# Another order in the first steps of a routed projection kernel: bias rows first, the third pair loaded in halves and turned on TensorE

### What does this kernel compute?

```python
W = weights[condition]                              # 64 of 16 matrices, 128 x 128
h = einsum('bct,bcd->bdt', x, W)                    # 64 x 128 x 2048
flat = h.reshape(64 * 128, 2048)
logits = einsum('th,eh->te', flat, router_weight) + router_bias   # 8192 x 64
scores = softmax(logits)
topk_w, topk_idx = top_k(scores, 8)
w_sum = topk_w.sum(-1)                              # per token
w_dense = scatter of topk_w to 64 columns
out = x + (flat * w_sum + w_dense @ expert_bias).reshape(x.shape)
```

### What does the change do?

In the beginning the loads are issued in another order: pairs 0, 1 and 2 come in halves of 1024 columns, the router's bias and the experts' bias rows are issued between the halves of pair 1, and pair 2's loads are issued once the experts' rows have landed. `EARLY` is 3 in place of 2, so that TensorE turns all of pair 2, the second load of it into `x_turn` falls away, and GpSimd casts the high part of its weights. TensorE, ScalarE and VectorE execute pair 0's softmax at other slots of the second step; GpSimd casts the experts' rows ahead of pair 1's weights, subtracts the low part of half of the rows between pieces of `x_lo`, and VectorE subtracts the other half. The four transposes ahead in the third step become two slots in which the projection goes first. The body of the loop is the same.

```diff
@@ -44,7 +44,7 @@
 XRING = 8
 WRING = 8
 UNROLL = 4
-EARLY = 2
+EARLY = 3
 TURNED = 1
 
 
...
@@ -243,33 +242,41 @@
                 sp.dma_start(w_sb[:, place, :], weights[bass.ds(s, 1), :, :].rearrange("a c d -> c (a d)")
                              ).then_inc(w_loaded[place], 16)
 
-            def load_first(r, cols, landed):
-                sp.dma_start(x_sb[:, r, cols], x[r, :, cols]).then_inc(landed[r], 16)
-
-            sp.dma_start(router_sb[:, 0:HALF], router_weight[:, 0:HALF]).then_inc(router_loaded[0], 16)
-            load_first(0, slice(0, PIECE), first_loaded)
-            load_first(1, slice(0, PIECE), first_loaded)
+            def load_half(o, r, h):
+                b = 2 * o + r
+                cols = slice(h * HALF, (h + 1) * HALF)
+                landed = x_loaded[b] if h else first_loaded[b]
+                sp.dma_start(x_sb[:, b, cols], x[b, :, cols]).then_inc(landed, 16)
+
+            def load_router(h):
+                cols = slice(h * HALF, (h + 1) * HALF)
+                sp.dma_start(router_sb[:, cols], router_weight[:, cols]).then_inc(router_loaded[h], 16)
+
+            load_router(0)
+            for r in range(2):
+                load_half(0, r, 0)
             sp.dma_start(cond_sb[:, :], condition).then_inc(cond_loaded, 16)
-            for r in range(2):
-                load_first(r, slice(PIECE, HALF), second_loaded)
-            sp.dma_start(router_sb[:, HALF:T], router_weight[:, HALF:T]).then_inc(router_loaded[1], 16)
-            for r in range(2):
-                load_first(r, slice(HALF, T), x_loaded)
+            load_router(1)
+            for r in range(2):
+                load_half(0, r, 1)
             sp.wait_ge(cond_loaded, 16)
             for r in range(2):
                 load_weights(0, 0, r)
             for r in range(2):
-                load(0, 1, r)
+                load_half(1, r, 0)
+            sp.dma_start(bias_sb[:, :], router_bias.to_broadcast([P, E])).then_inc(bias_loaded, 16)
+            for r in range(2):
+                sp.dma_start(expert_sb[r * E:(r + 1) * E, :], expert_bias).then_inc(expert_loaded, 16)
+            for r in range(2):
+                load_half(1, r, 1)
             for r in range(2):
                 load_weights(0, 1, r)
-            sp.dma_start(bias_sb[:, :], router_bias.to_broadcast([P, E])).then_inc(bias_loaded, 16)
-            for r in range(2):
-                sp.dma_start(expert_sb[r * E:(r + 1) * E, :], expert_bias).then_inc(expert_loaded, 16)
-            for r in range(2):
-                load(0, 2, r)
+            sp.wait_ge(expert_loaded, 32)
+            for h in range(2):
+                for r in range(2):
+                    load_half(2, r, h)
             for r in range(2):
                 load_weights(0, 2, r)
-            load_turned(0, 2)
             sp.wait_ge(router_in_ps, 2)
             for r in range(2):
                 load(0, 3, r)
@@ -306,9 +313,9 @@
                 r, n = v % 2, v // 2
                 if n == TURNED and not early(m, o):
                     return
-                if first(m, o) and n < PH:
-                    pe.wait_ge((first_loaded, second_loaded)[n][r], 16)
-                if n == (PH if first(m, o) else 0):
+                if early(m, o) and n == 0:
+                    pe.wait_ge(first_loaded[2 * o + r], 16)
+                if n == (PH if early(m, o) else 0):
                     pe.wait_ge(x_loaded[(2 * o + r) % XRING], loads(m, o, r))
 
                 wait(pe, xt_lo_ready, SLOTS * (4 * m + o) + v - 3)
@@ -383,9 +390,10 @@
                 pe.matmul(acc, w[:, 1, :], x_hi[:, r, cols], start=False, stop=False)
                 if v == 0:
                     pe.wait_ge(kept_t_ready, 4 * m + o + 1)
-                if first(m, o) and v == 0:
-                    pe.wait_ge(expert_ready, PH)
-                    pe.wait_ge(expert_rest_ready, PH)
+                if first(m, o) and v < PH:
+                    pe.wait_ge(expert_low_ready, v + 1)
+                elif first(m, o) and v < PIECES:
+                    pe.wait_ge(expert_rest_ready, v - PH + 1)
                 pe.matmul(acc, kept_t_hi[:, o % 2, r, :], expert_hl[:, cols], start=False, stop=False)
                 pe.matmul(acc, kept_t_lo[:, o % 2, r, :], expert_hl[:, cols],
                           start=False, stop=True).then_inc(p_ready, 1)
@@ -409,29 +417,33 @@
             def step(m, j, new, mid, old):
                 i = UNROLL + j
                 for v in range(SLOTS):
-                    if new and i == 2 and v < 4:
-                        if v == 0:
-                            for ahead in range(4):
-                                transposes(m, i, ahead)
-                    elif new:
+                    if i == 1 and v == 0:
+                        route(m, 0, PIECES - 1)
+                    if new and (i != 2 or v >= 2):
                         transposes(m, i, v)
-                    if mid and v == (6 if i == 1 else 7):
+                    if mid and v == 7 and i != 1:
                         turn_kept(m, i - 1)
                     if old:
                         project(m, i - 2, v)
                     if mid and v == 3:
                         score(m, i - 1)
+                    if i == 2 and v == 1:
+                        transposes(m, i, v)
                     if mid and v == 1:
                         turn_z(m, i - 1)
 
-                    if mid and v == 0:
+                    if mid and v == 0 and i != 1:
                         route(m, i - 1, PIECES - 1)
+                    if i == 2 and v == 0:
+                        transposes(m, i, v)
                     if new and v in ((2, 4, 6) if old else (3, 5, 7)):
-                        if i == 0 and v == 3:
-                            turn_router(1)
                         if i == 0 and v in (3, 7):
                             pe.wait_ge(router_ready, 1 + v // 7)
                         route(m, i, v // 2 - 1)
+                    if i == 0 and v == 3:
+                        turn_router(1)
+                    if i == 1 and v == 5:
+                        turn_kept(m, 0)
 
             steps(pe, step)
 
@@ -519,13 +531,17 @@
                             w_high(m, i, r)
                     if i == 0 and v == 4:
                         router_high(1)
-                    if mid and v == (0 if i == 1 else 1):
+                    if mid and v == (0 if i in (1, 2) else 1):
                         zt_copy(m, i - 1)
-                    if i == 1 and v == 7:
-                        kept_high(m, 0)
                     if new:
                         xt_high(m, i, v)
-                    if mid and v == (4 if i == 1 else 6):
+                    if i == 1 and v == 4:
+                        x_high(m, 0, 0, 0)
+                        norm(m, 0)
+                        kept_high(m, 0)
+                    if i == 1 and v == 5:
+                        x_high(m, 0, 0, 1)
+                    if mid and v == 6 and i != 1:
                         norm(m, i - 1)
                     if mid and v == 7 and i != 1:
                         kept_high(m, i - 1)
@@ -533,7 +549,7 @@
 
                     if old and v in (0, 2):
                         x_high(m, i - 2, 1, v // 2)
-                    if mid and v in (5, 6):
+                    if mid and v in (5, 6) and i != 1:
                         x_high(m, i - 1, 0, v - 5)
                     if mid and v == (3 if i == 1 else 4):
                         exponentials(m, i - 1)
@@ -554,7 +570,7 @@
                 r = v % 2
                 i = 4 * m + o
                 if v == 2 * TURNED:
-                    dve.wait_ge(x_turn_loaded[o % 2], 16 * GROUPS * (2 * m + o // 2))
+                    dve.wait_ge(x_turn_loaded[o % 2], 16 * GROUPS * (2 * m + o // 2 - (o + 1) % 2))
                 wait(dve, xt_lo_ready, SLOTS * i + v - 3)
                 dve.transpose(xt_ps[v % 4][:, :].rearrange("p (q g c) -> p q g c", g=GROUPS, c=32),
                               x_turn[:, o % 2, r, :, :].rearrange("p g (c q) -> p q g c", c=32)
@@ -628,7 +644,7 @@
                 cols = slice(n * PIECE, (n + 1) * PIECE)
                 dve.wait_ge(expert_hi_ready, PIECES)
                 dve.tensor_tensor(expert_hl[E:2 * E, cols], expert_sb[E:2 * E, cols],
-                                  expert_hl[E:2 * E, cols].bitcast(F32), ALU.subtract).then_inc(expert_rest_ready, 1)
+                                  expert_hl[E:2 * E, cols].bitcast(F32), ALU.subtract).then_inc(expert_low_ready, 1)
 
             router_low(0)
 
@@ -638,30 +654,40 @@
 
                     if i == 0 and v == 4:
                         router_low(1)
-                    if mid and v == (3 if i == 1 else 4):
+                    if i == 1 and v == 0:
+                        z_sum(m, 0)
+                    if i == 1 and v == 1:
+                        dve.wait_ge(bias_loaded, 16)
+                        add_bias(m, 0)
+                        dve.wait_ge(logits_ready, 1)
```

(86 more changed lines are left out.)

### What did one profiled run look like?

How to read it: one execution, slowest core, us unless ns; L and a number is a source line. 1 busy time by engine, 2 the same in 40 slices (tenths; PEclk the granted TensorE clock), 3 DMA queues, 4 the chain that set the end, 5 groups by cost and what they waited for, 6 DMA issues and landing times.

```text
span 554.8 us, 12629 instructions
## 1 busy us (share of the span) xinstructions
PE 541.2 (98%) x3360; PEld 476.0 (86%) x3360; DVE 470.8 (85%) x1056; ACT 366.0 (66%) x831; POOL 358.3 (65%) x336
## 2 busy tenths in 40 slices
PE   5889999999999999999999999999999999999997
PEld 4878888888888888888888888888888888888875
DVE  2588889988889898889898888998888998888965
ACT  3467666677666667666667766667767667766661
POOL 0396665776665676665677666677566577566575
PEclk9989999999999999999999999999999999999999
DMA  8987899888899888889888889888889888889336
GB/s 234 310 212 237 301 323 297 268 311 276 300 302 314 266 293 289 294 293 331 270 281 291 300 275 344 274 272 310 273 291 334 285 282 290 275 295 321 151 152 227
DMA packets 61778, 155.96 MB, mean 281 GB/s; under 512 B 5314, under 2 KB 44226, under 8 KB 45634
## 3 DMA queue, kind: packets, MB, share of 16 engines
q1 hardware_dynamic: 61762, 155.77, 84.6%
HBM read 88.64 MB, written 67.11 MB: 281 GB/s over the span
## 4 chain that ended last, share of the span: by engine, by line
PE 91%; DMA 3%; SPq 3%; DVE 1%; issue 1%; ACT 0%; ACTq 0%
PE zt_ps L333 20%; PE xt_ps L321 14%; PE p_ps L389 11%; PE p_ps L381 10%; PE p_ps L383 10%; PE p_ps L382 10%; PE p_ps L390 10%; DMA x_turn<-x 3%; PE scores_ps L356 2%; PE scores_ps L365 1%; PE scores_ps L347 1%; SPq L234 1%; DMA cond_sb<-itok_B 1%; SPq L242 1%; SPq L243 0%
## 5 line engine op out<-in xcount | busy, mean ns | idle before, releaser
L699 POOL TENSOR_TENSOR x_lo<-x_sb,x_hi 128x512 fp32r<-128x512 f32 x256 | 325.0, 1297 | 168.6 <-ACT x_hi L459 168.6
L549 DVE TENSOR_TENSOR xt_lo<-xt_ps,xt_hi 128x512 fp32r<-128x512 f32 x256 | 175.0, 685 | 63.8 <-ACT xt_hi L451 61.3
L451 ACT CAST xt_hi<-xt_ps 128x512 fp32r<-128x512 f32 x256 | 148.3, 583 | 105.5 <-PE xt_ps L321 86.9
L615 DVE SCALAR_TENSOR_TENSOR out_sb<-p_ps,w_sum,x_sb 128x512 f32<-128x512 f32 x256 | 188.9, 738 | 5.7 <-PE p_ps L390 5.6
L459 ACT CAST x_hi<-x_sb 128x1024 fp32r<-128x1024 f32 x128 | 134.2, 1049 | 0.5 <-PE p_ps L390 0.5
L333 PE MATMUL zt_ps<-xt_hi,router_hl 128*128 128x256 f32 x512 | 129.5, 285 | 0.1
L333 PE MATMUL zt_ps<-xt_lo,router_hl 128*128 128x256 f32 x512 | 129.1, 284 | 0.0
L321 PE MATMUL xt_ps<-ident,x_sb 128*128 128x128 f32 x784 | 119.6, 277 | 1.2 <-DMA x_sb<-x 1.1
L381 PE MATMUL p_ps<-x_hi,w_hl 128*128 128x512 f32 x256 | 118.5, 463 | 0.0
L333 PEld LDWEIGHTS zt_ps<-xt_hi,router_hl 128*128 128x128 f32 x512 | 97.9, 191 | 6.9 <-DVE xt_lo L549 0.8
L321 PEld LDWEIGHTS xt_ps<-ident,x_sb 128*128 128x128 f32 x784 | 95.0, 146 | 10.1 <-DMA x_sb<-x 2.0
(11 more groups left out here) (40 smaller groups left out, 371.4 us busy)
## 6 DMA issues: line engine op xcount, KB each, us to landing
out<-out_sb SPq DMA_DIRECT2D x63, 1024.0 KB, 5.0
x_sb<-x SPq DMA_DIRECT2D x62, 1024.0 KB, 7.3
x_turn<-x SPq DMA_DIRECT2D x120, 128.0 KB, 5.7
w_sb<-L_cond_weights SPq DMA_DIRECT2D x64, 64.0 KB, 5.9
x_sb<-x SPq DMA_DIRECT2D x4, 256.0 KB, 5.0
x_sb<-x SPq DMA_DIRECT2D x2, 512.0 KB, 8.5
out_sb<-L_ffn_expert_bias SPq DMA_DIRECT2D x2, 512.0 KB, 12.4
out<-out_sb SPq DMA_DIRECT2D x4, 256.0 KB, 3.4
```

Of the source, the lines that this page charges most:

```text
L451: act.copy(xt_hi[:, n % 2, :, r, :], xt_ps[v % 4][:, :].rearrange("p (q c) -> p q c", c=P)).then_inc(xt_hi_ready, 1)
L549: dve.tensor_tensor(xt_lo[:, n % 2, :, r, :], xt_ps[v % 4][:, :].rearrange("p (q c) -> p q c", c=P), xt_hi[:, n % 2, :, r, :].bitcast(F32) ...
L615: dve.scalar_tensor_tensor(out_sb[:, r, cols], p_ps[n % 2][:, :], w_sum[:, o % 2, r:r + 1], x_sb[:, (2 * o + r) % XRING, cols], ALU.mult, ...
L699: pool.tensor_tensor(x_lo[:, r, cols], x_sb[:, (2 * o + r) % XRING, cols], x_hi[:, r, cols].bitcast(F32), ALU.subtract).then_inc(x_lo_read ...
```

### What were the times without the change?

| what | before |
|---|---|
| median of three runs | 557.86 us (557.49 to 557.99) |
| profiled execution, its own time | 556.62 us |
| its span | 554.8 us |
| TensorE matmuls busy | 541.2 us, 98% |
| VectorE busy | 470.8 us, 85% |
| ScalarE busy | 366.0 us, 66% |
| GpSimd busy | 358.3 us, 65% |
| mean rate of the DMA queues | 281 GB/s |
| busy TensorE in 44.0 to 60.3 us | 16.3 of 16.3 us |

### What was expected?

TensorE was taken to bound the kernel nearly everywhere (98% busy), with gains only in the first 33 us; 3 + 1 (clock) + 1 - 1.2, about 4 us, gave 554.0 us, range 551.4 to 556.7 us.

### Faster or slower?

About level: a run takes 0.35% less time than it did.

The changed kernel takes 556.48 us (median of 20 runs) beside 558.44 us for the kernel before (20 runs): a ratio of 0.9965, 95% interval 0.995 to 0.9979. That is 1.96 us faster, about half of the 3.9 us that were forecast. Its profiled execution is the fastest of its 20, 555.04 us with a span of 553.2 us (before: 556.62 and 554.8 us).

The account below looks back on a forecast made before the run.

Parts of the forecast that it names:

- The direction and the place: Whole kernel: faster by over 0.2% at chance 0.82, through TensorE's waits and slow running in the first 33 us only.
- kept weights 3 us sooner: Pair 0's softmax ahead on VectorE, kept weights turned and split directly: kept weights ready about 3 us sooner.
- 1 us for the clock: TensorE at granted clock 0.60 in the four us from 28 us: roughly 1 us lost there would be regained.
- 1 us for the beginning: First router chunk ahead of the router's second turning: perhaps 1 us gained, part of it lost to larger first loads.
- 1.2 us for the turning of pair 2: TensorE turns pair 2's second quarter: 8 added transposes of 0.15 us each, a cost of 1.2 us.
- 2.56 us of waiting for the kept weights: TensorE's wait before turning pair 0's kept weights, until 29.05 us; counted within 2.6 us idle.
- The experts ahead: Experts' bias issued ahead of pair 1's second halves, pair 2 waiting for it: its cast should be off the path.
- its alternative as harmless: Pair 2's 0.5 MB second load and VectorE's two relays: said not to be what TensorE waited for.
- The feared case: Third step: waiting for experts empties DMA queues, pair 2 late, TensorE stalls about 6 us, 560 us; slower overall had 0.06.

### Why was the prediction half right?

The direction and the place were right: all of the change lies ahead of the steady pace, and the lead of 1.6 us in the traces, once reached, is the same to the end. The size was not: 1.96 us (558.44 to 556.48, ratio 0.9965) for a forecast of about 4. That was the sum of kept weights 3 us sooner, 1 us for the clock and 1 us for the beginning, less 1.2 us for the turning of pair 2. In the two profiled executions the kept weights came 0.1 us sooner behind their scores, the beginning was 2.45 us shorter, and from pair 0's scores to the ninth product of the projection (pair 1's first), where the extra turning lies, it took 1.13 us longer; for the clock the runs resolve nothing. So the direction came out right by another term than the one that it mainly rested on.

**The main cause of the gain is the faster beginning**, which was put at 1 us. Pair 0 comes in halves, with the router's second half ahead of pair 0's second half, and the first router product goes ahead of the router's second turning. With this alone undone, and the softmax still ahead, the kernel took 559.64 us, ratio 1.0029 (1.0002 to 1.0055) to the kernel before, so that 0.64% is lost against the changed kernel. In the traces, TensorE's first work to pair 0's scores took 17.72 us before and 15.27 us after. Some 1.5 us of these 2.45 are the same work at the slower rate for longer: the first eight router products, the router's second turning and the next turning of x took 4.1 us before (11.34 to 15.48) and 2.7 us after (10.53 to 13.19). That part is in some measure luck of the execution, the fastest of 20: in two other traces with the new beginning the same work took 3.8 us. Over the traces the stretch took 15.3 to 16.9 us with the new beginning (six executions, middle 16.3) and 17.7 to 20.0 with the old one (three, middle 17.7). With the router's turning alone put first again the kernel took 558.30 us, ratio 0.9979 (0.9951 to 1.0008), so that by the medians most of the gain is in the loads. Its one trace, of an execution 2.6 us above that median, took 18.55 us for the stretch and does not bear this out, so how much the loads and the order on TensorE each bring stays open.

**The step that failed is the largest term: kept weights 3 us sooner because the softmax goes ahead.** They were turned 2.6 us sooner (29.05 to 26.46 us), but pair 0's scores already came 2.5 us sooner. From the scores on, it took 6.61 us before, 6.52 after, and 6.49 with the softmax put back at its old slots; and that kernel took 556.60 us, ratio 0.9954 (0.9931 to 0.9978), no slower than the changed one. The order did bring VectorE's end of the softmax 1.6 us nearer to the scores (28.09 less 22.44 is 5.65 us; 23.98 less 19.94 is 4.04). But ScalarE, which scales the kept weights next, had a cast of x of 1.05 us put ahead of it, at 24.77, behind a cast at 24.29 that waited for a turned block, and began at 25.72. What one in-order queue gained, another gave back, by this trace.

**Waits were moved, not removed.** The forecast took off 2.56 us of waiting for the kept weights. TensorE's router products came to wait 2.13 us for blocks that VectorE splits behind the softmax, and 1.70 us for a block that it splits behind the experts' low part. Exchanging that one split with the experts' second piece cut the second wait to 0.80 us and the stretch from the turned kept weights to the first product of the projection by 0.9 us in the trace; in the times, 555.88 us and ratio 0.9958 (0.9933 to 0.9982), it is not clear of the noise. Scores to first product, where the prediction saw about 4 us (kept weights and clock), gave 0.15 us, and that with eight transposes (0.80 us) moved out of it to behind the first product.

**The 1 us for the clock did not come.** The forecast gave it for the stretch at a granted clock of 0.60 behind the long wait. With that wait filled with unused products, the kernel before kept a clock of 1.00 there, 0.999 over its runs, and took 558.58 us, ratio 0.9995 (0.9969 to 1.0021). That interval alone leaves room for 1 us; in the traces it took 20.74 us from the turned kept weights to the ninth product with the wait filled and 20.68 without. What came next was set by the other engines' queues: ScalarE was busy for all of 32 to 36 us in the filled kernel before. The changed kernel, with its two waits filled, took 556.99 us, no less than without.

The new order has a clock question of its own. In four of the six unfilled traces with the softmax ahead the granted clock fell behind the wait for VectorE's split, of 2.1 to 2.5 us there, and the kept weights came 7.4 to 7.9 us behind the scores. In the other two, with waits of 2.1 us, it stayed at 1.00, and they came 6.52 us behind. The 13 runs of the changed kernel with a mean granted clock of at least 0.999 have a median of 556.14 us, the other seven of 558.01. Whether the clock is the cause is not shown: filled, the changed kernel kept at least 0.998 in every run and was no faster.

**The experts ahead are needed, as foreseen**, and by more than that: with their rows loaded behind pair 1 the kernel took 561.57 us, ratio 1.0034 (1.001 to 1.0058), and in its trace a router product waited 4.71 us for a block that VectorE splits behind the experts' low parts.

**The extra turning of pair 2 was counted as a price of 1.2 us, and its alternative as harmless.** The price is there: from pair 0's scores to the ninth product it takes 28.42 us in place of 27.29, 1.13 us more, of which the eight added transposes are about 0.8 (eight took 32.37 to 33.17 us in the kernel before). But in the new order of loads the alternative costs more: with the second load and the relays restored the kernel took 558.82 us, ratio 0.9999 (0.997 to 1.0027), by the medians 0.34% above the changed one; the load landed only at 38 us and a router product then waited 1.55 us. The feared case, that pair 2's load behind the experts empties the queues and TensorE stalls for 6 us in the third step, did not come with the pair turned on TensorE.

The parts do not add: the beginning, the early experts and the turning of pair 2, undone one by one, cost 0.64, 0.69 and 0.34%, and all together bring 0.35%. Without the beginning or the early experts the new order is slower than the old one, without the turning it is about equal to it, and without the early softmax it loses nothing.

### What carries over to other kernels?

When one chain is to be hurried over several in-order engines, measure it from its own start, not from the kernel's, and read on each engine what now stands ahead of each link and what has been put behind it: here a cast of 1.05 us on ScalarE, behind another that came late, gave back 1.5 of the 1.6 us that VectorE had gained. A stretch at half clock need not cost its share: behind the long wait of the kernel before, other queues set the pace. Fill the wait with unused products, and the price can be read. Undo the parts of a rearrangement one by one: in a chain each may look worth more than all together.

### What was not expected of the hardware?

TensorE's first work ran at about half its later rate, though the granted clock reads 1.00. In the kernel before, the router's products follow each other by 0.21 us from 12.77 us on, and in the changed one by 0.12 us from 10.78:

```profile
12.77 0.41 PE L333 MATMUL zt_ps<-xt_lo,router_hl 128*128 128x256 f32 x1
12.98 0.41 PE L333 MATMUL zt_ps<-xt_hi,router_hl 128*128 128x256 f32 x1
```

```profile
10.78 0.28 PE L340 MATMUL zt_ps<-xt_lo,router_hl 128*128 128x256 f32 x1
10.90 0.28 PE L340 MATMUL zt_ps<-xt_hi,router_hl 128*128 128x256 f32 x1
```

0.21 us is also the pace of these products from 31.00 to 32.07 us in the kernel before, where the granted clock was at half (0.50 over 30.6 to 32.2 us). The Trainium skill, "TensorE: Matmul & The Clock Gate", Part 1, names the two levels, 1.2 and 2.4 GHz; the paces agree with them, the clock column of the first microseconds does not. Where the rate rises differs by execution: with the same code up to there, these products still went at 0.21 us from 11.35 us on in the trace of the kernel in which one split changed places with the experts' second piece.

The same subtraction for 64 x 512 of the experts takes VectorE 0.69 us, 0.90 us where GpSimd makes low parts of x beside it (27.80 us in the changed kernel), and once 1.77 us, again beside them (30.88 us with the experts loaded behind pair 1). The Trainium skill, "SBUF — State Buffer", section "Who interferes with whom", says that a VectorE instruction with two inputs in SBUF contends with a GpSimd instruction that reads SBUF; these rows agree. Here that lay on the path, since the next split stood behind it.
